# Graph network layer, 16 batches on one core: the supports of batches 4 and 5 computed during the first pair, logarithms in new groups, the pairs in another order, the last update gate in one piece

**Trace summary.** How to read it: one execution, slowest core, us unless ns; L and a number is a source line. 1 busy time by engine, 2 the same in 40 slices (tenths; PEclk the granted TensorE clock), 3 DMA queues, 4 the chain that set the end, 5 groups by cost and what they waited for, 6 DMA issues and landing times.

```text
span 421.1 us, 7761 instructions
## 1 busy us (share of the span) xinstructions
PE 405.2 (96%) x2593; PEld 354.0 (84%) x2593; DVE 353.6 (84%) x945; ACT 294.2 (70%) x782; POOL 163.0 (39%) x143
## 2 busy tenths in 40 slices
PE   8899899999999999999999999999999999989992
PEld 4585786799988998899988998899988998879981
DVE  7788998799975999679975999679985999689755
ACT  5378997688387774878387784878387783878343
POOL 3577435253325514253324524244324524152211
PEclk9999999999999999999999999999999999999997
DMA  7963011203220050203220040203320010001001
GB/s 303 376 229 125 2 54 73 100 2 122 80 100 1 2 174 26 102 0 107 97 100 0 2 177 25 101 0 99 105 97 4 0 51 2 2 0 51 0 2 51
DMA packets 9590, 30.98 MB, mean 74 GB/s; under 512 B 1104, under 2 KB 1616, under 8 KB 7376
## 3 DMA queue, kind: packets, MB, share of 16 engines
q1 hardware_dynamic: 9552, 30.50, 20.2%
HBM read 26.30 MB, written 4.19 MB: 72 GB/s over the span
## 4 chain that ended last, share of the span: by engine, by line
PE 82%; ACT 7%; DVE 5%; POOL 2%; DMA 2%; issue 1%; SPq 0%; ACTq 0%; POOLq 0%; DVEq 0%
PE bank_q L1535 13%; PE bank_p L1535 12%; PE bank_s L1445 10%; PE bank_d L1550 3%; PE bank_p L1430 3%; PE bank_p L1432 3%; PE bank_p L1431 3%; PE bank_q L1432 3%; PE bank_q L1431 3%; PE bank_q L1430 3%; PE bank_q L1486 2%; PE bank_y L1431 2%; PE bank_y L1430 2%; PE bank_y L1432 2%; PE bank_d L1431 2%; PE bank_d L1432 2%
## 5 line engine op out<-in xcount | busy, mean ns | idle before, releaser
L1445 PE MATMUL bank_s<-xt,adj_sb 128*128 128x128 f32 x416 | 48.6, 275 | 0.0
L1445 PEld LDWEIGHTS bank_s<-xt,adj_sb 128*128 128x128 f32 x416 | 47.5, 192 | 0.6 <-DMA adj_sb<-in_adj_t 0.6
L1065 DVE TENSOR_TENSOR e<-e,adj_sb 128x512 f32<-128x512 f32 x64 | 43.6, 684 | 0.4
L350 POOL TENSOR_TENSOR xd<-x1t,nn 128x512 f32<-128x512 f32 x15 | 19.6, 1303 | 61.4 <-ACT nn L670 61.4
L324 POOL TENSOR_TENSOR norm<-ss,pow_half 128x4 f32<-128x4 f32 x16 | 23.3, 1454 | 50.6 <-ACT squares L539 50.6
L609 ACT ACTIVATE e<-bank_d 128x512 f32<-128x512 f32 x64 | 37.3, 588 | 1.5 <-PE bank_d L1550 1.1
L1070 DVE TENSOR_TENSOR am_lo<-e,am_hi 128x512 fp32r<-128x512 f32 x56 | 37.7, 682 | 0.8 <-ACT am_hi L615 0.8
L615 ACT ACTIVATE am_hi<-e 128x512 fp32r<-128x512 f32 x56 | 34.9, 628 | 1.1 <-DVE e L1065 0.8
L640 ACT ACTIVATE ghn<-bank_d,der 128x512 f32<-128x512 f32 x16 | 11.0, 689 | 35.1 <-PE bank_d L1432 33.9
L343 POOL TENSOR_TENSOR cv<-u,x1t 128x512 f32<-128x512 f32 x16 | 20.6, 1314 | 33.6 <-DVE u L1082 33.6
L550 ACT ACTIVATE y<-y,nbias,rstd 128x128 f32<-128x128 f32 x64 | 26.3, 483 | 2.5 <-DVE nbias L997 2.5
(11 more groups left out here) (285 smaller groups left out, 1251.4 us busy)
## 6 DMA issues: line engine op xcount, KB each, us to landing
adj_sb<-in_adj_t SPq DMA_DIRECT2D x16, 1024.0 KB, 5.4
out<-y_out SPq DMA_DIRECT2D x15, 256.0 KB, 4.2
x_rows<-in_x SPq DMA_DIRECT2D x14, 256.0 KB, 2.6
x_late<-in_x SPq DMA_DIRECT2D x4, 512.0 KB, 10.2
w_st<-in_w_conv SPq DMA_DIRECT2D x1, 1088.0 KB, 8.8
x_ahead<-in_x SPq DMA_DIRECT2D x2, 512.0 KB, 17.6
gru_st<-in_w_gru SPq DMA_DIRECT2D x1, 576.0 KB, 15.9
x_early<-in_x SPq DMA_DIRECT2D x2, 256.0 KB, 6.5
```

The source lines that it names most:

```text
L1065: dve.tensor_tensor(e[:, i, t, :], e[:, i, t, :], adj_sb[b % 4][:, t, :], ALU.mult).then_inc(S["am_done"], 1)
L1445: last = pe.matmul(support_bank(n)[:, tile(t)], adj_sb[n % 4][:, j, tile(t)], weighted(n)[:, j, :], start=j == 0, stop=j == T - 1)
```

**Timings so far.**

| | us |
|---|---|
| median of 3 runs | 422.57 |
| lowest, highest | 421.91, 422.92 |
| the profiled execution | 422.88 |
| its span in the profile | 421.1 |
| TensorE busy | 405.2 (96%) |
| VectorE busy | 353.6 (84%) |
| ScalarE busy | 294.2 (70%) |
| GpSimd busy | 163.0 (39%) |

**Reference program.**

```python
x_tangent = artanh(|x|) * x / |x|                      # logmap0, per row
support   = einsum('bij,bjd->bid', adj, x_tangent)
y = layernorm(x + project(tanh(|support|) * support / |support|))

h      = relu(bn(conv1d(y, conv1_w, 1 tap)))
x_conv = relu(bn(conv1d(h, conv2_w, 17 taps)) + y)
s      = y @ w_se.T + b_se                             # 3 numbers per point
A      = exp(-(sq_i + sq_j - 2 s_i.s_j)) * adj
x_nmp  = A @ relu(y @ w_msg.T + b_msg)
r, z   = sigmoid(gates([x_conv, x_nmp], y))
n      = tanh(gi_n + r * gh_n)
out    = layernorm(y + (1 - z) * n + z * y)
```

**Change tried.**

- The supports of batches 4 and 5 (`EARLY`) move out of the step of the second pair to behind `main_conv1(1)`, where matmuls on zeros stood. Their adjacency (1 MB each) is loaded into a place of its own, once the filters are built, and once more later for the distance weights; the results are copied from PSUM to SBUF (`raw`), one by ScalarE, one by VectorE.
- The waves of logarithms become batches 0, 1, 2 to 5 and 6 to 15 (before: 0, 1, 2 and 3, 4 to 7, 8 to 15). The rows of batches 4 and 5 are loaded ahead of the convolution's weights, and ScalarE sums their squares in place of VectorE, which keeps one chunk.
- Batches 2 and 3 enter `nmp` as whole float32 too (`FULL`), so their high and low halves are no longer made.
- The second pair has a list of its own, without supports. The lists of all other pairs keep their operations in another order on all engines.
- The gate z of the last batch is taken in one piece of 512 columns; its first part (`gate_x`) stands before the last distance sums.
- Matmuls on zeros: 16 calls of 512 columns, before 20.

```diff
...
 HALF = T // 2
-WAVES = [0, 1, 2, 4, 8, B]
+WAVES = [0, 1, 2, 6, B]
 AHEAD = 4
+EARLY = (4, 5)
+
+FULL = 4
 CHUNKS = 6
 CHUNK = 2
-BY_VECTOR = 2
+BY_VECTOR = 1
...
         square = sb("square", [128, 2 * T, SE])
         da = [sb(f"da{i}", [128, N], F32R) for i in range(2)]
         db = [sb(f"db{i}", [128, N], F32R) for i in range(2)]
+        prep = ExitStack()
+        raw = sb("raw", [128, 2, N], where=prep)
+        prep.close()
         msg_hi = sb("msg_hi", [128, 2 * T, 128], F32R)
         cs = sb("cs", [128, 2, 130])
         u = sb("u", [128, 2, 258])
         xc_hi = sb("xc_hi", [128, 2, N], F32R)
+        prep = ExitStack()
+        x_five = sb("x_five", [128, T, 128], where=prep)
+        zeros = sb("zeros", [128, N], where=prep)
+        prep.close()
         nm_hi = sb("nm_hi", [128, N], F32R)
         nm_lo = sb("nm_lo", [128, N], F32R)
...
         prep.close()
         am_hi = sb("am_hi", [128, 2, T, N], F32R)
 
         prep = ExitStack()
...
 
         def support_bank(n):
-            return bank_y if n == 1 else bank_p[1] if n == 2 else bank_s
+            return bank_y if n in (1, 4) else bank_p[1] if n in (2, 5) else bank_s
+
+        def support(n):
+
+            return raw[:, n - 4, :] if n in EARLY else support_bank(n)
 
         def rows_of(n):
             return x_early[n - 2] if n in (2, 3) else x_rows[n % 2]
 
         def rows_ahead(c):
-            return x_ahead[c][:] if c < BY_VECTOR else x_late[:, c - BY_VECTOR]
+            return x_ahead[c][:] if c < 2 else x_late[:, c - 2]
 
         def weighted(n):
 
-            return y_out[1] if n in (1, 3) else xt
...
                 sp.dma_start(adj_sb[b % 4][:], adj_dram[b]).then_inc(S[f"adj_in{b % 4}"], 16)
 
+            def load_adj_early(b):
+
+                sp.wait_ge(S["filt_vec"], 2)
+                sp.wait_ge(S["filt_copy"], 2)
+                sp.wait_ge(S["filt_pool"], 1)
+                sp.wait_ge(S["filt_cc"], 1)
+                sp.wait_ge(S["filt_pc"], 1)
+                sp.wait_ge(S["sum_sq_done"], AHEAD * T)
+                sp.dma_start(adj_early[b - 4][:], adj_dram[b]).then_inc(S[f"adj_early{b - 4}"], 16)
+
...
             load_adj(0)
             for i in range(2):
                 sp.dma_start(x_early[i][:], xr_dram[2 + i]).then_inc(S[f"x_early{i}"], 16)
...
+            load_x(4)
+            load_x(5)
             sp.dma_start(gru_st[:], w_gru).then_inc(S["prep_gru"], 16)
-            for c in (0, 1, 4, 5, 2, 3):
+            load_adj_early(4)
+            load_adj_early(5)
+            for c in (1, 4, 5, 2, 3):
                 load_ahead(c)
             for k in range(PAIRS):
                 if k < PAIRS - 2:
-                    load_x(2 * k + 4)
+                    if k > 0:
+                        load_x(2 * k + 4)
                     load_adj(2 * k + 4)
                 if k > 0:
                     store(2 * k - 2)
                     store(2 * k - 1)
                 if k < PAIRS - 2:
-                    load_x(2 * k + 5)
...
-            roots(1)
             front_xt(0)
             roots(2)
-            filter_copies(0)
             front_pow_norm(0)
+            filter_shared()
             front_xt(1)
             front_xt(2)
+            filter_copies(0)
+            front_pow_rstd(1, 0, T)
+            front_pow_norm(1)
             front_xt(3)
-            front_pow_norm(1)
+            front_xt(4)
             filter_copies(1)
-            front_pow_rstd(1, 0, T)
+            front_pow_rstd(2, T, 2 * T)
+            front_pow_norm(2)
             channel_vectors()
-            front_pow_norm(2)
-            front_pow_rstd(2, T, 2 * T)
-            filter_shared()
...
+            front_xt(5)
             sums(0)
             sums(1)
...
 
             def front_squares(n):
-                act.wait_ge(S["supp_mm"], n + 1)
+                if n in EARLY:
+                    act.wait_ge(S[f"raw{n - 4}_done"], 1)
+                else:
+                    act.wait_ge(S["supp_mm"], n + 1)
                 if n > 0:
                     act.wait_ge(S["ss_done"], T * n)
                 for t in range(T):
-                    act.activation(squares[:, t, :], support_bank(n)[:, tile(t)], ACT.Square,
+                    act.activation(squares[:, t, :], support(n)[:, tile(t)], ACT.Square,
                                    accum_out=ss[n % 2][:, t:t + 1]).then_inc(S["ss_done"], 1)
+
+            def front_raw(n):
+                act.wait_ge(S["supp_mm"], n + 1)
+                act.activation(support(n), support_bank(n)[:], ACT.Copy).then_inc(S[f"raw{n - 4}_done"], 1)
 
             def front_tanh(n):
...
                 act.wait_ge(S["msgv_done"], b + 1)
                 act.wait_ge(S["msgv3_done"], b // 2 + 1)
-                if b < 2:
+                if b < FULL:
...
...
             logs(0)
             sum_early(0)
             sum_early(1)
+            squares_ahead(0)
+            front_squares(0)
             logs(1)
-            front_squares(0)
             logs(2)
             front_tanh(0)
-            filter_high(0)
+            filter_cc()
             front_squares(1)
             conv1_high()
+            tanh_table()
+            filter_pc()
+            front_tanh(1)
+            front_x1(0)
+            front_squares(2)
+            filter_high(0)
             filter_high(1)
-            filter_cc()
-            front_tanh(1)
-            front_squares(2)
-            front_x1(0)
...
                 dve.wait_ge(S[f"ahead_in{c}"], 16)
                 for k in range(CHUNK * T):
-                    ins = dve.bn_stats(st_ahead[:, c * CHUNK * T + k, :], x_ahead[c][:, k, :])
+                    ins = dve.bn_stats(st_ahead[:, k, :], x_ahead[c][:, k, :])
                 ins.then_inc(S["ahead_done"], 1)
 
             def sums_ahead():
 
-                c = slice(AHEAD * T, AHEAD * T + BY_VECTOR * CHUNK * T)
-                dve.wait_ge(S["ahead_done"], BY_VECTOR)
+                c = slice((AHEAD + CHUNK * BY_VECTOR) * T, (AHEAD + CHUNK * BY_VECTOR + CHUNK) * T)
+                dve.wait_ge(S["ahead_done"], 1)
                 small(dve.tensor_tensor(log_up[:, c], st_ahead[:, :, 1], st_ahead[:, :, 1], ALU.mult))
                 small(dve.tensor_tensor(log_down[:, c], st_ahead[:, :, 4], st_ahead[:, :, 4], ALU.mult))
                 small(dve.tensor_tensor(log_up[:, c], log_up[:, c], log_down[:, c], ALU.add))
...
                 dve.scalar_tensor_tensor(fac[i][:], th[i][:], MAX_NORM, rnorm[i][:], ALU.min, ALU.mult
                                          ).then_inc(S["fac_done"], 1)
 
+            def front_raw(n):
+                dve.wait_ge(S["supp_mm"], n + 1)
...
                 i = b % 2
                 dve.wait_ge(S["exp_done"], T * b + t + 1)
+                if b in EARLY and t == 0:
+                    dve.wait_ge(S[f"adj_in{b % 4}"], 32)
                 dve.tensor_tensor(e[:, i, t, :], e[:, i, t, :], adj_sb[b % 4][:, t, :], ALU.mult).then_inc(S["am_done"], 1)
 
             def main_am_low(b, t):
                 i = b % 2
-                dve.wait_ge(S["amhi_done"], T * (b - 2) + t + 1)
+                dve.wait_ge(S["amhi_done"], T * (b - FULL) + t + 1)
                 dve.tensor_tensor(am_lo[:, i, t, :], e[:, i, t, :], am_hi[:, i, t, :].bitcast(F32), ALU.subtract
                                   ).then_inc(S["amlo_done"], 1)
...
 
             def tail_o(b):
                 i = b % 2
-                for k, c in enumerate(halves(b)):
-                    dve.wait_ge(S["gate_done"], b + k + 1)
-                    dve.scalar_tensor_tensor(xd[i][:, c], nn[:, c], 4.0, xd[i][:, c], ALU.mult, ALU.add).then_inc(S["o_done"], 1)
+                dve.wait_ge(S["gate_done"], b + 1)
+                dve.scalar_tensor_tensor(xd[i][:], nn[:], 4.0, xd[i][:], ALU.mult, ALU.add).then_inc(S["o_done"], 1)
...
...
                 return pe.matmul(out_ap, w_hi, v_lo, start=False, stop=stop)
 
             def front_support(n):
-                pe.wait_ge(S[f"adj_in{n % 4}"], 16 * (n // 4 + 1))
+                if n in EARLY:
+                    pe.wait_ge(S[f"adj_early{n - 4}"], 16)
+                else:
+                    pe.wait_ge(S[f"adj_in{n % 4}"], 16 * (n // 4 + 1))
+                adj = adj_early[n - 4] if n in EARLY else adj_sb[n % 4]
                 pe.wait_ge(S["xt_done"], n + 1)
-                if n == 3:
-                    pe.wait_ge(S["y1_done"], T)
+                if n in (3, 4, 5):
+                    pe.wait_ge(S["y1_done"], T * (n - 2))
                 elif n % 2 == 0 and n > 2:
                     pe.wait_ge(S["nmlo_done"], n - 2)
                 elif n > 3:
                     pe.wait_ge(S["y1_done"], T * n)
                 for t in range(T):
                     for j in range(T):
-                        last = pe.matmul(support_bank(n)[:, tile(t)], adj_sb[n % 4][:, j, tile(t)], weighted(n)[:, j, :], start=j == 0,
```

(200 more changed lines are left out.)

665 lines of the change are left out of this document (360 added, 305 removed).

**Outcome.** Slower: a run takes 1.2% more time than it did.

The changed kernel takes 427.86 us (median; 427.0 to 428.66), the kernel before 422.60 us in the same comparison: a ratio of 1.0119, interval 1.0101 to 1.0137. It is slower by 5.3 us; the forecast was 2.4 us faster.

What follows compares the result with a forecast made beforehand. TensorE was taken to set the time except at the two ends; -5 + 1.1 + 1.0 + 0.5 - 0.7 + 0.7 + 0.2 = -2.2 us, about 420.3 us; predicted 420.2 us, range 416.5 to 423.8 us.

Steps and rivals of the forecast that it cites:

- The start, and the moved supports: First two pairs: two supports of 3.57 us each fill TensorE's idle or filler time; these pairs together end about 5 us earlier.
- 5 us of room: TensorE before 88 us: matmuls on zeros, idle time and smaller waits that the moved supports can fill, -5 us.
- 1.1 us for the distance sums in whole float32: Eight distance sums at 0.86 us replace three passes at about 0.24 us, 0.14 us each, +1.1 us.
- 1.0 us for waits in the second pair: Second pair loses the supports that covered its chain from features to distances, +1.0 us.
- 0.5 us for the start: Earlier squares on ScalarE and more loads at the start may cost +0.5 us.
- TensorE sets the time, so the new order should give nothing: Middle steps: TensorE busy 47.00 of 47 us, VectorE 39.73, so reordering inside these steps gives nothing.
- half of the 1.5 us of idle time there: Last pair: the new order may win back half of TensorE's 1.5 us idle time between features and distances, -0.7 us.
- The z gate: Last batch's gate at the end: whole columns instead of halves, +0.2 us; its earlier passes, +0.7 us.
- Its first three passes ahead of the last reset gate: Last pair: z gate passes now precede the reset gate whose end releases the closing chain, +0.7 us.
- The strongest way to the other side: Start: early adjacency queues behind all filters, TensorE stands still before the supports, 3 to 4 us lost, 424 us; slower 0.20.

**Why the prediction was wrong.**

The forecast was 420.2 us, faster; the kernel took 427.86 us, slower by 5.3 us. The main cause is the new order of the middle pairs, which the prediction priced at nothing: each of the five steps takes 48.35 us where it took 47.54, 4 us in all. With the old order put back in the last pair alone the kernel took 425.1 us, with the old order in the middle pairs too 421.0 us.

**The start, and the moved supports: right.** The prediction moved two supports (the first layer's products of adjacency and points) of batches 4 and 5 into idle and filler time of the first pair. Its own terms for it come to -2.4 us (5 us of room, less 1.1 us for the distance sums in whole float32, 1.0 us for waits in the second pair and 0.5 us for the start). The third pair began 2.9 us earlier in the profiled execution, and in the kernel that had only this part of the change the time was 1.7 us below the kernel before. The parts can be told in the traces as well. The second pair's factors came at 89.80 us, before at 91.51 us, with one support of 3.57 us more ahead of them and one group of transposes (0.44 us) less: 4.8 us of room, net of what the start cost. From there to the third pair's factors the way shrank from 47.61 to 46.41 us, with one support less and that group of transposes more: 1.9 us for the sums and the waits together, where 2.1 us were forecast. The waits themselves were over-priced: one of 0.44 us shows. The stretch from 44 to 50 us, which had 1.4 us of idle TensorE, is full.

**"TensorE sets the time, so the new order should give nothing": the step that failed.** It was argued from totals: TensorE busy for 47.00 of 47 us, VectorE for 39.73. That TensorE is full says only that a new order cannot gain there, and that VectorE has 7 us to spare in a step does not say that it cannot lose. It can lose, wherever the new list asks for a result sooner than VectorE can have it. Between the features (small inputs of the distances) and the second `h_lo` (the low half of the convolution's input), VectorE has a row of operations without a gap: 3.3 us before the change, 5.1 us after it. The statistics of both earlier batches (`tail_stats`, 1.7 us) were put ahead of the second `h_lo`; `tail_o`, the last operation on a finished output, fell beside a GpSimd sum, which stretched it from 0.69 to 1.50 us; one multiplication of 0.7 us left the row. TensorE's new list needs the result of `tail_o` after one product of 0.6 us, and stood still for it for 0.5 us: from the start of that product to the transposes it is 1.32 us, where the product alone takes 0.64 us in the kernel before, so most of the 0.8 us by which the step grew is at this place. The runs show that it is the row and not one wait in it. Doing `tail_o` earlier moved the wait to the next result (step 48.36 us); a second product as cover moved it to `h_lo` (48.34 us); taking 0.84 us of statistics out of the row, alone, changed nothing as TensorE was already held ahead of it (48.35 us). The last two together, the second product and the statistics taken out, made the step 47.75 us and the kernel 423.38 us, with two lines moved, one on each engine; 3.0 us of the 4.5 us that this gave lie in the five steps.

**The last pair: forecast +0.2 us, measured +2.7 us.** This is the second step that failed: the forecast took 0.7 us off for half of the 1.5 us of idle time there, and the idle time grew to 2.2 us instead (TensorE from the seventh pair's factors to the last reset gate, less the wait of the middle step). The new lists put two products ahead of the factors, three relus ahead of the features on ScalarE and the statistics of an earlier batch (0.89 us) ahead of them on VectorE; TensorE waits 0.43, 0.38 and 1.02 us, and two small operations of the features on VectorE take 0.80 and 1.00 us beside GpSimd's sums, 0.24 and 0.20 us before. With the last pair in its old order the kernel took 425.12 us. With the features taken earlier in the new order, the factors came 0.9 us sooner, of which 0.4 us was left at the last reset gate. From the seventh pair's factors to the last reset gate the last pair's new order takes 82.5 us in executions that kept the clock, its old one 80.7 us, both behind the new middle pairs: 1.8 us, of which 0.7 us are the z gate's moved passes (below).

**The clock, which the prediction did not weigh in the last pair.** In the profiled execution the granted clock fell to 0.50 (1.2 GHz) for 6.8 us behind these waits, and the way from the last pair's factors to the last reset gate took 36.3 us. Four other profiled executions, of kernels changed in the middle pairs alone, have the same three waits: in two the clock stayed at 1.00 and the way took 33.9 us, in two it fell for 3.4 us and the way took 35.1 and 34.9 us. So the long fall costs 2.4 us and a short one 1.0 to 1.2 us when they come; as a mean of these five that is 0.9 us, an estimate, which with the 1.8 us of the order makes up the 2.7 us. Matmuls as filler at these waits brought 0.7 us in the median, of the same size, but less than the comparison can tell from nothing. A fall came near 23 us too: in five of the nine profiled executions with the changed start, where the second pair's factors came at 89.8 to 90.8 us behind a fall of 3.4 us, at 93.1 us behind one of 6.8 us, and at 88.9 to 89.7 us without one. The kernel before shows none there in its one profiled execution, behind a wait of 2.00 us where the changed kernel waits 1.89 us; what decides it is not shown. The Trainium skill ("TensorE: Matmul & The Clock Gate", Part 1) says that the gate's window runs freely and that the same kernel therefore has its first matmuls slow in a number that differs from run to run; falls that come in some executions and not in others, with the same waits, agree with that.

**The z gate: right in size.** Taking it in whole columns was priced at +0.2 us; from the last reset gate to the end it is 12.4 us, 12.3 us before. Its first three passes ahead of the last reset gate were priced at +0.7 us; in the traces the gates have 67 matmuls in place of 64 between the seventh pair's factors and that gate, at 0.23 us each. No run undid them alone.

**The strongest way to the other side was the wrong one.** It was named as early adjacency that comes late with TensorE standing still before the supports, for 424 us. In the trace no wait stands before the two early supports.

What stays open: whether a product between the small matmuls at the head of the step gives back its last 0.2 us, whether the 1.0 to 1.5 us that the two edits brought outside the steps are more than noise, and what decides in which executions the clock falls.

**What to carry to other kernels.**

A list that keeps one engine full is full because the others deliver just in time; before calling a reorder free, take, on each engine that supplies it, the row of operations between two results that it hands over, add up their times, the stretched ones as they are, and lay the sum against the work that the waiting engine has in hand there. A wait that moves to the next operand when its own is mended says that the whole row is too long: shorten the row and widen the cover together, since here one without the other gave nothing. Judge the parts of a large change each by a landmark that every stage passes, and in more than one execution where a stage does not repeat, as the start here; the good part here was worth 2 us and was hidden under 7 us of loss.

**What the runs showed of the hardware.**

In these traces a VectorE operation on two SBUF operands that meets one of GpSimd's sums ends late by about what is left of the sum: each of two 128x512 operations that take 0.69 us elsewhere takes 1.50 us when GpSimd's 128x384 sum is under way, and it is whichever of the two stands there in the list (`tail_o` in the changed kernel, `h_lo` with the two swapped). It goes the other way too: the `h_lo` that began with the sum, at 329.1 us, kept its 0.68 us, and the sum took 1.57 us, against 1.02 us at 325.1 us in the same step, where no such operation ran beside it. Small operations are hit harder in proportion, 0.20 us becomes 1.00 us. The statistics, which read PSUM, are not hit: in the kernel before, four of them took 0.88 us from 326.3 us on beside GpSimd's sums, as they do elsewhere (0.89 us), and the square of 128x24 right behind them took 0.51 us in place of 0.18 us. The Trainium skill ("SBUF — State Buffer", Terms) describes the pair of ports that VectorE and GpSimd share as an exclusive lock, held for a whole instruction; the 0.8 us by which the second operation grows fit that: at 329.71 us, where `tail_o` begins, the sum has 0.95 us to go. No run here took GpSimd's sum away to prove it.
